# A gated recurrence of 2048 steps: state and candidate handed over in quarters instead of halves

## The diff under test

The state's parts and the candidate are handed over in quarters (one chunk of two columns each) instead of halves. H now closes its output chunks one after another, after 10, 16, 24 and 32 matmuls, each with its own total, tanh and scan; its first two chunks' matmuls are ordered so that six need only the first half of `rh_part`. R goes input chunk by input chunk, 8 matmuls for each quarter of `h_part`, with a wait for each. The two scans a half (`kept` and `new`) become one scan a quarter, of ten places a value (`h + z (n - h)`), so `k_term` and `kept_share` go, and ScalarE writes the old state into `n_term` instead (`old_state`). The update gate comes by a sigmoid in place of a tanh. R and H share a PSUM tensor of four banks (`quad`), all totals read columns into which ScalarE put a seed, and the seeds of the two inner chunks of H and those of R are written by ScalarE after R's sigmoids. The projection's two stores by ScalarE stand together. VectorE's instructions per step go from 21 to 23.

```diff
-    STREAMS = (PARTS, PARTS, 1)
-    STEP, HIGH, LOW, RUN, WIDE = 7, 2, 6, 24, 48
-    AGAIN = LOW - HIGH
-    SLOT = WIDE + RUN
-    PITCH = HS * STEP + RUN - B * STEP
-    KEEP, NEW = 0, 1
+    RH_STEP, RH_HIGH, H_STEP, H_HIGH, AGAIN = 7, 2, 10, 5, 4
+    RUN, WIDE = 24, 48
+    RH_PITCH = HS * RH_STEP + RUN - B * RH_STEP
+    AT = [2, 0, 1, 3]
...
-        h_fac, z_fac = (sb(f"{n}_fac", [P, S, STEP]) for n in "hz")
-        r_term, k_term, n_term = (sb(f"{n}_term", [P, S, STEP]) for n in "rkn")
-        UP_H, UP_N = PART_SCALE / H_SCALE, PART_SCALE / 2
-        ROUND_H, ROUND_N = (1.5 * 2.0 ** 23 * bound / 2 ** 11 for bound in (H_SCALE, 2.0))
-        h_cur, z_two, z_keep, cand = h_fac[:, :, 1], z_fac[:, :, 1], k_term[:, :, 0], n_term[:, :, 0]
-        h_part = sb("h_part", [P, 2 * PARTS * PITCH + RUN], F16)
-        rh_part = sb("rh_part", [P, 2 * PITCH + RUN], F16)
-        th_z = sb("th_z", [P, S])
+        h_fac, r_term = (sb(n, [P, S, RH_STEP]) for n in ("h_fac", "r_term"))
+        z_fac, n_term = (sb(n, [P, S, H_STEP]) for n in ("z_fac", "n_term"))
+        UP, ROUND = PART_SCALE, 1.5 * 2.0 ** 23 / 2 ** 11
+        h_cur, z_now, z_inv, cand = h_fac[:, :, 1], z_fac[:, :, 3], z_fac[:, :, 7], n_term[:, :, 0]
+        h_part = sb("h_part", [P, K * RUN], F16)
+        rh_part = sb("rh_part", [P, 2 * RH_PITCH], F16)
+        z_up = sb("z_up", [P, 2])
+        z_raw = sb("z_raw", [P, S])
...
-        pair_r, pair_z, pair_h = (ctx.enter_context(nc.psum_tensor(f"pair_{n}", [P, 2, 512], F32)) for n in "rzh")
-        ps_r, ps_z, ps_h = ([pair[:, hf, :] for hf in range(2)] for pair in (pair_r, pair_z, pair_h))
-        SUM = 256
-        H_SLOT, H_SUM = 256, 128
-        def addends(banks):
-            runs = banks[:, 0:SLOT * HC].rearrange("p (m a c) -> p m a c", c=RUN, m=HC)[:, :, :, 0:B * STEP]
-            return runs.rearrange("p m a (b c) -> p m b a c", c=STEP)[:, :, :, :, HIGH:LOW + 1:AGAIN]
-        def candidate_cols(banks):
-            runs = banks.rearrange("p (m c) -> p m c", c=H_SLOT)[:, :, WIDE - RUN:WIDE - RUN + B * STEP]
-            return runs.rearrange("p m (b c) -> p m c b", c=STEP)[:, :, HIGH:LOW + 1:AGAIN]
+        quad = ctx.enter_context(nc.psum_tensor("quad", [P, K, 512], F32))
+        pair_z = ctx.enter_context(nc.psum_tensor("pair_z", [P, 2, 512], F32))
+        R_AT, H_AT, R_SUM, H_SUM = 0, 128, 384, 400
+        def cols(banks, g):
+            at, high, step = (H_AT, RH_HIGH, RH_STEP) if g == H else (R_AT, H_HIGH, H_STEP)
+            slots = banks.rearrange("p q c -> p (q c)").rearrange("p (m c) -> p m c", c=512 if g == H else 256)
+            runs = slots[:, :, at + WIDE - RUN:at + WIDE - RUN + B * step]
+            return runs.rearrange("p m (b c) -> p m c b", c=step)[:, :, high:high + AGAIN + 1:AGAIN]
...
+            for t, at, value in ((h_fac, 2, UP), (h_fac, 6, UP), (h_fac, 3, -1.0 / UP), (r_term, 1, ROUND), (r_term, 2, -ROUND * UP),
+                                 (z_fac, 1, -1.0), (z_fac, 2, -1.0), (z_fac, 4, 1.0), (z_fac, 5, -UP), (z_fac, 6, 1.0 / UP), (z_fac, 8, -1.0),
+                                 (n_term, 4, ROUND), (n_term, 5, ROUND * UP)):
+                nc.gpsimd.memset(t[:, :, at], value)
...
+            def tile(g, m, k, part, closing=False):
+                parts, at, step, to = ((rh_part, k // HC * RH_PITCH + k % HC * B * RH_STEP, RH_STEP, quad[:, AT[m], H_AT:H_AT + WIDE]) if g == H
+                                       else (h_part, k * RUN, H_STEP, (quad if g == R else pair_z)[:, m // HC, m % HC * 256:m % HC * 256 + WIDE]))
+                repeats, run = (1, B * step) if closing else (WIDE // RUN, RUN)
+                to = to[:, WIDE - repeats * RUN:WIDE].rearrange("p (r c) -> p r c", c=RUN)[:, :, 0:run]
+                return nc.tensor.matmul(to, u_part[:, g, part, k, m * P:(m + 1) * P],
+                                        parts[:, at:at + run].unsqueeze(1).broadcast_to([P, repeats, run]),
+                                        start=False, stop=False, skip_group_check=True)
+            def tiles(g, ms, ks, closes=False):
+                n = [(m, k, part) for m in ms for k in ks for part in range(PARTS)]
+                for m, k, part in n:
+                    last = tile(g, m, k, part, closes and (m, k, part) == n[-1])
+                return last
+            def reset_gate(t1):
+                first, second = range(HC), range(HC, K)
+                for k in range(K - 1):
+                    pe.wait_ge(s[f"hs{k}"], t1)
+                    if k == 0:
+                        pe.wait_ge(s["n1_in"], t1)
+                    tiles(R, first, [k])
+                    if k == 0:
+                        pe.wait_ge(s["n2_in"], t1 * 2 - 1 if isinstance(t1, int) else pe.snap(t1 * 2 - 1))
+                    tiles(R, second, [k])
+                pe.wait_ge(s[f"hs{K - 1}"], t1)
+                tiles(R, first, [K - 1], closes=True).then_inc(s["r0_mm"], 1)
+                tiles(R, second, [K - 1], closes=True).then_inc(s["r1_mm"], 1)
             def update_gate(hf):
-                tiles = [(m, k, part) for m in range(HC) for k in range(K) for part in range(PARTS)]
-                for n, (m, k, part) in enumerate(tiles):
-                    last = tile(ps_z[hf], m, Z, hf * HC + m, k, part, h_part, n == 0, n == len(tiles) - 1)
-                last.then_inc(s[f"z{hf}_mm"], 1)
+                tiles(Z, range(hf * HC, (hf + 1) * HC), range(K), closes=True).then_inc(s[f"z{hf}_mm"], 1)
+            def candidate(t1):
+                early, late = range(HC), range(HC, K)
+                pe.wait_ge(s["rh0"], t1)
+                tiles(H, [0], early)
+                pe.wait_ge(s["seeds_in"], t1)
+                tiles(H, [1], early[:1])
+                pe.wait_ge(s["rh1"], t1)
+                tiles(H, [0], late, closes=True).then_inc(s["h0_mm"], 1)
+                tiles(H, [1], early[1:])
+                tiles(H, [1], late, closes=True).then_inc(s["h1_mm"], 1)
+                for m in late:
+                    tiles(H, [m], range(K), closes=True).then_inc(s[f"h{m}_mm"], 1)
...
-                    staggered(ps_r, R, h_part, "hs", "r", t1)
+                    reset_gate(t1)
                     for hf in range(2):
                         update_gate(hf)
-                    staggered(ps_h, H, rh_part, "rh", "h", t1)
+                    candidate(t1)
...
+                A(z_raw[:, half[hf]], pair_z[:, hf, R_SUM:R_SUM + HS], ACT.Sigmoid, scale=scale_reg[Z]).then_inc(s[f"z{hf}_in"], 1)
+            def candidate(q, t1):
+                act.wait_ge(s[f"h{q}_sum"], t1)
+                A(n_term[:, quarter[q], 0:8:7], twice(quad[:, AT[q], H_SUM:H_SUM + B]), ACT.Tanh, scale=scale_reg[H]).then_inc(s[f"n{q}_in"], 1)
+            def old_state():
+                return A(n_term.rearrange("p s (a c) -> p s a c", a=2)[:, :, :, 1:4:2],
+                         h_cur.unsqueeze(2).unsqueeze(3).broadcast_to([P, S, 2, 2]), ACT.Copy)
...
+                        store_projection(proj[0], proj[1], 1).then_inc(s["xp_ok"], 1)
                     prv = act.snap(ring + (u - 1) if u else (ring + (2 * TB - 1)) % (2 * TB))
+                    cur = act.snap(ring + u)
                     nxt = act.snap(ring + (u + 1) if u < count - 1 else (ring + count) % (2 * TB))
                     for hf in range(2):
                         reset_gate(hf, t1)
+                    seed(quad[:, 0:2], H, slice(1, K - 1, 1), cur)
+                    seed(quad[:, 0:2], R, slice(0, K, 1), nxt).then_inc(s["seeds_in"], 1)
+                    update_gate(0, t1)
+                    old_state()
+                    update_gate(1, t1)
                     A(hist[:, :, bass.ds(prv, 1)], h_cur.unsqueeze(2), ACT.Copy)
-                    if proj is not None and u == K:
-                        store_projection(proj[0], proj[1], 1).then_inc(s["xp_ok"], 1)
-                    update_gate(0, t1)
-                    seed(pair_r, R, nxt)
-                    kept_share(0, t1)
-                    update_gate(1, t1)
-                    kept_share(1, t1)
                     candidate(0, t1)
-                    seed(pair_z, Z, nxt)
                     candidate(1, t1)
+                    seed(pair_z, Z, slice(0, K, 1), nxt)
+                    candidate(2, t1)
+                    candidate(3, t1)
                     if proj is not None and u == K:
                         act.wait_ge(s["xp_ok"], act.snap(proj[2] + 1))
-                    seed(pair_h, H, nxt)
+                    seed(quad[:, 2:4], H, slice(0, K, K - 1), nxt)
...
-            def total(banks, hf, name):
-                V.tensor_reduce(banks[hf][:, SUM:SUM + HS].rearrange("p (m b) -> p m b", b=B),
-                                addends(banks[hf]), AX_XY, ALU.add).then_inc(s[f"{name}{hf}_sum"], 1)
-            def candidate_total(hf):
-                V.tensor_reduce(ps_h[hf][:, H_SUM:H_SUM + HS].rearrange("p (m b) -> p m b", b=B),
```

(148 more changed lines are left out.)

16 lines of the change are left out of this document (3 added, 13 removed).

## What the kernel has to compute

```python
# x: (2, 2048, 512) float32; U_z, U_r, U: 512 x 512
def step(h, xs):
    xzt, xrt, xht = xs                                # projections of the input, known ahead
    z = jax.nn.sigmoid(xzt + h @ U_z + vz)
    r = jax.nn.sigmoid(xrt + h @ U_r + vr)
    hh = jnp.tanh(xht + r * h @ U + vh)
    h_new = (1.0 - z) * h + z * hh
    return (h_new, h_new)
out = y + (h of every step)
```

## The kernel as it stood

| | before |
|---|---|
| median of three runs, us | 6173.7 |
| profiled execution, its own time, us | 6167.73 |
| its span, us | 6165.9 |
| TensorE matmul busy, us (share) | 5842.5 (95%) |
| VectorE busy, us (share) | 5335.8 (87%) |
| ScalarE busy, us (share) | 4024.5 (65%) |
| VectorE instructions | 43193 |
| matmuls | 200296 |
| mean granted TensorE clock, share of full | 0.996 |

### One profiled run, no edit

How to read it: one execution, slowest core, us unless ns; L and a number is a source line. 1 busy time by engine, 2 the same in 40 slices (tenths; PEclk the granted TensorE clock), 3 DMA queues, 4 the chain that set the end, 5 groups by cost and what they waited for, 6 DMA issues and landing times.

```text
span 6165.9 us, 494635 instructions
## 1 busy us (share of the span) xinstructions
PE 5842.5 (95%) x200296; PEld 5497.7 (89%) x200296; DVE 5335.8 (87%) x43193; ACT 4024.5 (65%) x25453; POOL 8.3 (0%) x28
## 2 busy tenths in 40 slices
PE   8999999999999999999999999999999999999999
PEld 7888888888888888888888888888888888888888
DVE  6888888888888888888888888888888888888888
ACT  3666666666666666666666666666666666666666
POOL 0000000000000000000000000000000000000000
PEclk8999999999999999999999999999999999999999
DMA  2000000000000000000000000000000000000000
GB/s 90 20 20 17 19 20 19 20 17 20 19 20 20 19 19 19 20 19 19 19 20 19 20 20 17 20 19 20 19 20 17 20 19 20 19 19 20 19 20 19
DMA packets 80317, 129.99 MB, mean 21 GB/s; under 512 B 12336, under 2 KB 18480, under 8 KB 80304
## 3 DMA queue, kind: packets, MB, share of 16 engines
q1 hardware_dynamic: 80304, 129.81, 6.1%
HBM read 20.46 MB, written 8.65 MB: 5 GB/s over the span
## 4 chain that ended last, share of the span: by engine, by line
PE 63%; DVE 30%; issue 5%; ACT 1%; DVEq 1%; DMA 0%; SPq 0%
PE pair_r L305 29%; PE pair_z L305 21%; PE pair_h L305 12%; DVE pair_h L586 9%; DVE h_part L590 8%; DVE z_fac L617 4%; DVE z_fac L622 3%; DVE rh_part L590 2%; DVE pair_z L582 2%; DVE pair_r L582 1%; ACT r_term L415 1%; DVEq L676 1%; DVE h_fac L651 1%; PE pair_z L261 0%; DVE zn L649 0%
## 5 line engine op out<-in xcount | busy, mean ns | idle before, releaser
L305 PEld LDWEIGHTS pair_r<-h_part,u_part 128*128 128x128 f16 x65568 | 1778.4, 96 | 642.3 <-DVE h_part L590 632.8
L305 PE MATMUL pair_r<-h_part,u_part 128*128 128x48 f16 (+1 forms) x65568 | 1978.7, 183 | 300.0 <-DVE h_part L590 175.2
L305 PE MATMUL pair_z<-h_part,u_part 128*128 128x48 f16 (+1 forms) x65552 | 1958.8, 182 | 0.0
L305 PE MATMUL pair_h<-rh_part,u_part 128*128 128x48 f16 (+1 forms) x65536 | 1937.4, 182 | 0.0
L305 PEld LDWEIGHTS pair_z<-h_part,u_part 128*128 128x128 f16 x65552 | 1797.7, 96 | 0.0
L305 PEld LDWEIGHTS pair_h<-rh_part,u_part 128*128 128x128 f16 x65536 | 1787.9, 96 | 0.0
L415 ACT ACTIVATE r_term<-pair_r 128x8 f32<-128x8 f32 x4098 | 750.8, 183 | 1518.2 <-DVE pair_r L582 1473.4
L582 DVE TENSOR_REDUCE pair_z<-pair_z 128x4 f32<-128x24 f32 x4097 | 784.6, 192 | 265.2 <-PE pair_z L305 114.3
L590 DVE TENSOR_TENSOR_SCAN rh_part<-h_fac,r_term 128x28 f16<-128x28 f32 x4098 | 866.9, 212 | 91.2
L586 DVE TENSOR_REDUCE pair_h<-pair_h 128x4 f32<-128x8 f32 x4096 | 703.9, 172 | 277.5 <-PE pair_h L305 272.6
L423 ACT ACTIVATE k_term<-th_z 128x8 f32<-128x8 f32 x4096 | 851.9, 208 | 65.5
(11 more groups left out here) (88 smaller groups left out, 3150.6 us busy)
## 6 DMA issues: line engine op xcount, KB each, us to landing
w_stage<-w_in SPq DMA_DIRECT2D x384, 256.0 KB, 2.3
x_tok<-in_x SPq DMA_DIRECT2D x68, 128.0 KB, 2.6
out_dram<-o_tok SPq DMA_DIRECT2D x66, 128.0 KB, 2.3
mlp_w<-in_L_cond_W SPq DMA_DIRECT2D x2, 1024.0 KB, 6.7
u_raw<-in_L_cond_U_r SPq DMA_DIRECT2D x1, 1024.0 KB, 6.7
u_raw<-in_L_cond_U_z SPq DMA_DIRECT2D x1, 1024.0 KB, 8.7
u_raw<-in_L_cond_U SPq DMA_DIRECT2D x1, 1024.0 KB, 11.5
w_in<-in_L_cond_W_r SPq DMA_DIRECT2D x4, 256.0 KB, 9.7
```

Of the source, the lines that this page charges most:

```text
L305: return nc.tensor.matmul(to[:, :, :, 0:run], u_part[:, g, part, k, gm * P:(gm + 1) * P], runs.unsqueeze(1).broadcast_to([P, repeats, n, r ...
```

## Timing with the edit

Run time went down by 4.6%.

| | before | after |
|---|---|---|
| median, us | 6172.7 (four runs) | 5890.9 (four runs, 5888.7 to 5891.5) |
| profiled execution, its own time / span, us | 6167.73 / 6165.9 | 5891.46 / 5889.6 |
| VectorE instructions, busy us | 43193, 5335.8 | 47287, 5308.2 |
| one pass of the inner loop (five steps), us | 14.84 | 14.08 |

The ratio of the times is 0.9543, with a 95% interval of 0.9526 to 0.9559: 282 us less. A pass is counted from R's start to R's start five steps on (3072.14 to 3086.98 before, 3062.17 to 3076.25 after); 384 passes of 0.76 us less, which hold 1920 of the 2048 steps, are 292 us, so the gain lies in the steps, and the rest of the program gave about 10 us back.

The account below looks back on a forecast made before the run. The prediction took two loops to bound a step, TensorE's at about 2.78 us and VectorE's at 2.80 to 2.87; it chose 2.82 instead of 2.95, 0.13 * 2048 = 266 us less, 5905 us, range 5790 to 6060.

Parts of the forecast that it names:

- The first scan behind the total of chunk 2: In H's tail: the first scan follows that total, closed after 24 matmuls; scan near 0.87 us, R near 1.13 instead of 1.33.
- R by quarters costing 0.03 us: In R on TensorE: its quarters follow at VectorE's pace, costing perhaps 0.03 us.
- TensorE's loop at 2.78 us: Step loop through TensorE: R and Z stay 1.61 us, R starts earlier after H, so it closes at about 2.78 us.
- The projection fits in: On TensorE before R: issued at 0.81 us into H and 0.47 long, the projection just leaves room.
- VectorE's loop at 2.80 to 2.87 us: Second loop, from last scan and `zn` to the second gated scan (1.23 us): 2.87 us, or 2.80 with some waiting removed.
- 2.82 us a step: Whole step: taken as 2.82 us against 2.95 before, 266 us less over 2048 steps, about 5905 us.
- The way to be slower: VectorE, with 23 instructions a step, falls behind and R's hand-overs stall TensorE: 3.00 us a step, 6275 us; slower: chance 0.11.

## Afterwards

### Why the prediction was right, and where its reasoning was not

The change hands the candidate and the state over in quarters; 5905 us with a range of 5790 to 6060 was forecast, and 5890.9 measured (6172.7 before). H is the candidate's product on TensorE, R the reset gate's, which opens the next step, and Z the update gate's between them. From H's start to R's the way leads over a total (VectorE), a tanh (ScalarE) and a scan (VectorE).

- **Main cause.** R's start hangs on the first scan of the new state, and both ways to that scan became eight matmuls shorter. H's first output chunk closes after 10 matmuls instead of 18: the first total starts 0.46 us into H instead of 0.64, and the tanh follows at the same distance. The total that stands right in front of the scan on VectorE closes after 24 matmuls instead of 32: it starts 0.81 us into H instead of 0.99, and the scan 0.08 after it in both kernels. R starts 1.14 us after H instead of 1.33. With the first chunk closing after 18 again and all else as in the change the kernel took 6186.9 us: the whole gain is gone. With it closing after 12 it took 5938.9. The part of the second way is read from the traces; no run moved it alone.
- **The first scan behind the total of chunk 2.** The prediction put this total, of H's third chunk, 0.76 us into H, the scan at 0.87 and R at 1.13. Measured were 0.81, 0.89 and 1.14, with the scan right behind that total, so this step held. Its working left out the other way, by the first chunk's total and tanh, which is only about 0.02 us shorter (an estimate: where the tanh comes last the scan starts 0.21 us after it, in the change 0.23). So it could not have said that a later first close costs anything; with the first chunk closing after 12 matmuls R started 0.04 us later, though the third chunk closed where it had.
- **R by quarters costing 0.03 us:** 0.04 measured. It also is a condition of the gain: with R waiting for halves the kernel took 6290.2 us.
- **TensorE's loop at 2.78 us:** four of five steps take 2.78 to 2.79. The projection fits in, as said.
- **VectorE's loop at 2.80 to 2.87 us: this step missed.** The prediction took it for the slower loop, and it held nothing up. `zn`, VectorE's product of update gate and candidate, started 1.58 us into H where 1.53 was forecast, but from it to the second gated scan it was 1.11 us instead of the 1.23 taken over from the kernel before. That scan started 2.69 us into the step, against 2.76, and TensorE goes from Z to H without a gap.
- **2.82 us a step:** the mean of a pass is 14.08/5 = 2.82, but it is four steps of 2.79 and one of 2.95. The long one comes from VectorE's way back in its loop, which the prediction did not have: with the loop's end moved to another place, that wait vanished, another came, and the kernel took 5953.7 us. The kernel before hid about half of it (its first step took 3.03 against 2.95), since its first total came later. The error in VectorE's loop and the missing way back nearly cancelled, so 2.82 was right partly by luck.
- **The way to be slower**, VectorE falling behind with 23 instructions instead of 21, did not happen. But it was close: with the two scans for the kept share put back, R starts 0.09 us later and takes 0.04 longer to hand over to Z, an undisturbed step is 0.124 us longer (254 us in all), and the kernel took 6325.7 us, of which another 169 us are 31 standstills of VectorE. So the single scan is not where the gain comes from, but most of the gain needs it.

The Trainium skill's page "TensorE: Matmul & The Clock Gate", section "Wait — 56ns, not 53.3ns?", says that matmuls never start less than about 25 ns apart, however few columns they have. The trace agrees: 32 matmuls of Z take 0.80 us from Z's start to H's, 25.0 ns each. By that rule the order of H's matmuls was there to be won and not their width; no run here tests the width.

### What to carry to other kernels

In a serial loop, follow the first result that the next stage needs, link by link (producer's close, total, function, scan, consumer), and ask after how many instructions the producer closes it. Do the same for whatever stands in front of that result's consumer in its engine's own order, since here the two ways were 0.02 us apart and one alone would have won next to nothing (an estimate; the run with the first chunk closed after 18 matmuls shows it for one of them). Check that the consumer can start on that grain and that the engine between has no extra work there: each of the three, undone alone (6186.9, 6290.2 and 6325.7 us), left the kernel slower than it was before the change, the last in part by standstills. Look at a whole loop pass: a way back that was hidden comes out when the wait in front of it shrinks.

### What the runs showed of the hardware

- The end of a VectorE loop pass delayed its next instruction although the trace names another engine: the total of Z's second half starts 0.38 us into H (3007.48 to 3007.86) in the first step of a pass and 0.18 in the others. With the loop's end moved, that delay was gone and the first gated scan started 0.51 us after the reciprocal instead of 0.24.
- Ten or eighteen more VectorE instructions in the body of the outer loop came with 31 standstills of 5 to 6 us, one an outer pass. The Trainium skill's page "Runtime: NRT & Kernel Launch", section "Instruction fetch mechanics", says that a taken branch whose target lies outside the small window of fetched instructions has to wait for a fetch. The place, at the top of the outer loop's body, fits; that the body's length is the cause was not isolated.
- After such a standstill TensorE ran at half its clock. Windows of the kernel with the scans put back (stretch, its length, busy us of PE, PEld, DVE, ACT and POOL, then granted clock, DMA share, GB/s): after 5 us without a matmul the granted clock was 0.50, the 1.2 GHz level, in the next 3.7 us, then 0.95 on average over 3 us, and 1.00, the 2.4 GHz level, after that. 32 matmuls of R took 1.40 us in the slow stretch instead of 1.03.

```profile
3001.50:3006.40 4.90, 0.00 (x1) 0.00 (x0) 0.91 (x11) 0.67 (x6) 0.00 (x0) 0.72 0.34 110
3006.50:3010.20 3.70, 3.70 (x96) 3.70 (x96) 3.07 (x25) 1.89 (x14) 0.00 (x0) 0.50 0.00 0
3010.20:3013.20 3.00, 2.94 (x103) 2.78 (x101) 2.89 (x28) 2.15 (x15) 0.00 (x0) 0.95 0.00 0
3013.20:3020.00 6.80, 6.40 (x214) 6.16 (x214) 6.57 (x62) 5.30 (x35) 0.00 (x0) 1.00 0.00 1
```
